# Eight-core graph network kernel: SyncE's loads issued one block later, and more idle-data products on TensorE in the Householder block

## The chip, the cores and the metric

One Trainium2 chip, 8 cores. Each core runs the same program on its own 16 of the 128 samples and shares nothing with the others. The time is device microseconds of the slowest core. The kernel before took 861.34 us (median of 3 runs, 858.86 to 877.36).

## The reference, cut to what matters

Input: x of 128 samples, each 120 nodes by 512 features, and one 120 x 120 adjacency matrix, the same for all samples. What is computed:

```
Ln = dinv * (diag(deg) - A) * dinv          # normalised Laplacian of the adjacency, 120 x 120
_, U = eigh(Ln)                             # its eigenvectors, needed by every sample
h = relu(layernorm(x))
agg = U^T h;  out = relu(agg W1 + b1) W2 + b2;  a non-local attention block on out gives z
x = x + (U z + z)
x = x + graph attention layer of relu(layernorm(x)), with weights W_lang, W_grav, W_V, W_O
```

The eigenvectors stand ahead of nearly everything else, so every core computes them by itself.

## The kernel before, in words

The program is a row of blocks. A block holds one list of instructions for each engine. At the end of a block all five engines, SyncE (SP) among them, wait for each other; only then does the next block begin on any of them.

- Block 1, lines 95 to 177, makes the Laplacian. SP issues the load of the adjacency matrix (L101), then, by `front.sync_start` and `prep.sync_start`, the load of this core's whole x (L1053, 3,840 KB), of W1 (L1054), seventeen loads of other weights (L1185) and the load of W_lang (L1186). GpSimd (POOL) makes constants. VectorE (DVE) and TensorE (PE) need the adjacency alone. The last DVE instruction is the memset at L177.
- Block 2, lines 206 to 400, is the Householder block: it turns the Laplacian into a tridiagonal matrix in 118 steps (`for j in range(STEPS)`), written out one after the other. SP has nothing to do in it. It opens with memsets on DVE (L306 to L311); the last of them lets PE run twenty idle-data products (`warm(20)`, L62: 128 x 256 zeros, written to a bank that nobody reads), and then PE makes the first row (L247).
- A step on PE is: the product for y (L255, waits for the updated matrix and for the column from POOL), p (L259), r (L264), a copy of the matrix into a bank (L267), two idle-data products, the two rank-one updates (L271, L272; they wait for the row u from DVE, L392, and for vn from ScalarE), and three idle-data products. ScalarE (ACT) copies the updated matrix back (L296). DVE makes the next row (L389) and runs some twenty small operations per step. POOL adds to the rotation matrix (L218).
- Block 3, from line 437, finds eigenvalues and vectors of the tridiagonal matrix on DVE. Beside it ACT, PE and POOL normalise x, multiply it by W1 and prepare the weights; here the loads of block 1 are first used (x at L1063). SP issues three more weight loads.
- Block 4 is the two layers over the 16 samples, in four groups of four.

The order of instructions on each engine is the order of the code; no planner moves them around the change. SP is a queue of its own: a load is issued when SP reaches it, and SP is held while the DMA rings are full.

Of the kernel before, what the change touches and what calls it, by code (L numbers as in the profile page):

```python
# [47 lines left out]


WARM_COLUMNS = 256  # L50
WARM_SOLVES, WARM_TAIL, WARM_END, WARM_LAST = 40, 12, 4, 12


# [5 lines left out]
def warm_products(nc, idle, bank, count):  # L59

    for _ in range(count):
        nc.tensor.matmul(bank[:, 0:WARM_COLUMNS], idle[:, 0:P], idle[:, 0:WARM_COLUMNS], start=True, stop=True)  # L62


def eigensolver(nc, outer, ctx, adj, keep, front, prep):
# [29 lines left out]
    with ExitStack() as own:  # L95
        ps_t, ps_d, ps_s = bank("lap_t", own), bank("lap_d", own), bank("lap_s", own)
        block = own.enter_context(nc.Block())

        @block.sync
        def _(sp):  # L100
            sp.dma_start(adj_sb[:, :], adj).then_inc(s_adj, 16)  # L101
            front.sync_start(sp)
            prep.sync_start(sp)

        @block.gpsimd
        def _(pool):
# [99 lines left out]
    with ExitStack() as own:  # L206
        ps_m, ps_y, ps_p, ps_r, ps_w = (bank("hh_" + n, own) for n in ("matrix", "y", "p", "r", "warm"))
        block = own.enter_context(nc.Block())

        @block.gpsimd  # L210
        def _(pool):
            G = nc.gpsimd
            pool.wait_ge(hh["begin"], 1)

            def turn_q(j):

                pool.wait_ge(hh["qm"], j + 1)
                G.tensor_tensor(qt[:, :], qt[:, :], q_add[:, :], ALU.subtract).then_inc(hh["qt"], 1)  # L218

            for j in range(STEPS):  # L220
                n = j + 1

                pool.wait_ge(hh["x"], n)
                G.tensor_tensor(c["alpha"][:, :], rowx[j % 2][:, j + 1:j + 2], nudges[:, N:N + 1], ALU.add)  # L224
                pool.wait_ge(hh["xsum"], n)
                G.tensor_tensor(c["xcol"][:, :], c["xsum"][:, :], nudges[:, j + 1:j + 2], ALU.add).then_inc(hh["xcol"], 1)  # L226

                pool.wait_ge(hh["nbeta"], n)
                pool.wait_ge(hh["xcol"], n)
                G.tensor_tensor(rowx[j % 2][:, j + 1:j + 2], c["alpha"][:, :], c["nbeta"][:, :], ALU.add).then_inc(hh["v0"], 1)  # L230
                if j:
                    turn_q(j - 1)
                pool.wait_ge(hh["vcol"], n)
                pool.wait_ge(hh["rcp"], n)
                G.tensor_tensor(c["vcn"][:, :], vcols[j % 2][:, :], pair_inv[:, 1:2], ALU.mult).then_inc(hh["vcn"], 1)
            turn_q(STEPS - 1)

        @block.tensor
        def _(pe):
            def warm(count):  # L240
                warm_products(nc, idle, ps_w, count)


            pe.wait_ge(hh["begin"], 1)
            warm(20)

            nc.tensor.matmul(ps_y[0:N, 0:N], ident[0:N, 0:1].to_broadcast([N, N]), mat[:, 0:N], start=True, stop=True)\  # L247
                .then_inc(hh["first"], 1)
            for j in range(STEPS):
                n = j + 1  # L250

                if j:
                    pe.wait_ge(hh["mat"], j)
                pe.wait_ge(hh["xcol"], n)
                nc.tensor.matmul(ps_y[0:N, 0:N], c["xcol"][:, 0:1].to_broadcast([N, N]), mat[:, 0:N],  # L255
                                 start=True, stop=True).then_inc(hh["y"], 1)

                pe.wait_ge(hh["vcol"], n)
                nc.tensor.matmul(ps_p[0:N, 0:N], vcols[j % 2][:, 0:1].to_broadcast([N, N]), mat[:, 0:N],  # L259
                                 start=True, stop=True).then_inc(hh["p"], 1)  # L260

                if j:
                    pe.wait_ge(hh["qt"], j)
                nc.tensor.matmul(ps_r[0:N, 0:N], vcols[j % 2][:, 0:1].to_broadcast([N, N]), qt[:, :],  # L264
                                 start=True, stop=True).then_inc(hh["r"], 1)

                nc.tensor.matmul(ps_m[0:N, 0:N], ident[0:N, 0:N], mat[:, 0:N], start=True, stop=False)  # L267
                warm(2)
                pe.wait_ge(hh["u"], n)
                pe.wait_ge(hh["vn"], n)  # L270
                nc.tensor.matmul(ps_m[0:N, 0:N], vn_row[:, :], u_row[:, 0:N], start=False, stop=False)  # L271
                nc.tensor.matmul(ps_m[0:N, 0:N], u_row[:, :], vn_row[:, 0:N], start=False, stop=True).then_inc(hh["upd"], 1)  # L272
                warm(3)
# [163 lines left out]
    with ExitStack() as own:  # L437
# [3 lines left out]
        block = own.enter_context(nc.Block())  # L441
# [563 lines left out]
def build(nc, x, adj, w, out):  # L1005
    with ExitStack() as ctx:
# [29 lines left out]
        with ExitStack() as solver:  # L1036
# [324 lines left out]
            prep.pe, prep.act_minus = prep_pe, act_minus  # L1361
            prep.dve_variance, prep.dve_norm, prep.dve_gate = prep_dve_variance, prep_dve_norm, prep_dve_gate
            eigensolver(nc, ctx, solver, adj, keep, front, prep)

        hid = sb("hid", [HID, N])
# [607 lines left out]
```

## Time and profile before

| | |
|---|---|
| median of 3 runs (lowest, highest) | 861.34 us (858.86, 877.36) |
| profiled execution | 857.9 us |
| span of its slowest core, core 2 | 856.0 us |
| spans of the eight cores | 846.8 to 856.0 us |
| core 2, busy: PE, DVE, ACT, POOL | 732.7, 651.5, 335.3, 201.4 us |
| core 2, Householder block | 27.1 to 361.2 us |
| DMA queue 1 (all loads and stores) | 17.07 MB, 7.9% of 16 engines' span |

PE and DVE are busy for most of the span, but which of them matters changes with the stage: the Householder block is a chain over DVE, PE and ACT, the next block is a chain on DVE, and the last 340 us are PE's. PE's busy share counts idle-data products as work. The profile gives for each stretch the clock that PE was granted, as a share of full speed.

### The profile page before, as it was taken

Reading aid. Unit: us, or ns where it says so; the run is one execution under the profiler, and the core shown is the slowest. Engines: PE = TensorE matmul, PEld = TensorE weight load, DVE = VectorE, ACT = ScalarE, POOL = GpSimd, SP = SyncE. Lnnn points to the kernel's source line nnn. Section 1 sums busy time; section 2 is a strip of 40 time slices with the busy share of each in tenths; the row PEclk is TensorE's granted clock in tenths of the full one; section 3 lists DMA queues with packets and bytes.
Section 4 is the critical chain, followed back from the end, with each engine's and each line's share of the span. In section 5 each row is a group of like instructions: output and inputs, shape, how many; then the busy total and the mean of one; then the engine's idle time right before and its main releaser. Section 6 shows DMA issues by size and latency. Waiting matters only on the chain. (4 is left out here: it accounts for less than half of the span.)

```text
span 856.0 us, 15434 instructions; the slowest of 8 cores (846.8 to 856.0 us)
## 1 busy us (share of the span) xinstructions
PE 732.7 (86%) x3906; PEld 520.0 (61%) x3906; DVE 651.5 (76%) x4408; ACT 335.3 (39%) x1065; POOL 201.4 (24%) x709
## 2 busy tenths in 40 slices
PE   0599999999999999875757458889999999999897
PEld 0367666666677777655543344457765776776485
DVE  1588999999999999898999984764576367547515
ACT  0234444444444444446463202344343334333321
POOL 0244555555444444423120000000000000000000
PEclk9967999999999999987879668999999999999999
DMA  9500000000000000010200003000003000300101
GB/s 170 114 2 2 2 2 2 2 3 2 2 2 2 2 2 2 2 49 2 99 1 0 0 1 92 1 1 1 0 1 93 1 1 1 93 1 1 46 1 47
DMA packets 11219, 18.06 MB, mean 21 GB/s; under 512 B 2441, under 2 KB 3075, under 8 KB 11131
## 3 DMA queue, kind: packets, MB, share of 16 engines
q1 hardware_dynamic: 11131, 17.07, 7.9%
q8 instruction: 32, 0.52, 0.3%
q14 instruction: 56, 0.46, 0.2%
HBM read 13.14 MB, written 3.93 MB: 20 GB/s over the span
## 5 line engine op out<-in xcount | busy, mean ns | idle before, releaser
L62 PE MATMUL hh_warm<-idle 128*128 128x256 bf16 x610 | 111.5, 284 | 20.6 <-DVE junk L311 20.6
L62 PEld LDWEIGHTS hh_warm<-idle 128*128 128x128 bf16 x610 | 52.0, 101 | 38.3 <-DVE junk L311 20.9
L290 ACT ACTIVATE y_scaled<-hh_y,off_and_ab_inv 120x119 f32<-120x119 f32 (+58 forms) x118 | 36.7, 311 | 75.6 <-DVE junk_y L372 75.6
L678 DVE SCALAR_TENSOR_TENSOR pivot_table<-q_inv,fold_noff,pivot_table 120x12 f32<-120x12 f32 (+1 forms) x354 | 64.5, 224 | 0.0
L271 PE MATMUL hh_matrix<-u_row,vn_row 1*120 1x120 f32 x236 | 56.5, 319 | 9.2 <-DVE u_row L392 5.9
L1454 POOL TENSOR_TENSOR rs<-ve,half_power 120x1 f32<-120x1 f32 x16 | 8.8, 548 | 225.2 <-DVE ve L1794 225.2
L675 DVE RECIPROCAL q_inv<-pivot_table 120x12 f32<-120x12 f32 (+1 forms) x354 | 59.6, 209 | 0.1
L271 PEld LDWEIGHTS hh_matrix<-u_row,vn_row 1*120 1x120 f32 x236 | 34.2, 183 | 40.2 <-DVE u_row L392 40.2
L282 ACT ACTIVATE hh_c_norm<-hh_c_s,half_power 120x1 f32<-120x1 f32 x118 | 34.8, 295 | 60.6 <-DVE junk L338 60.6
L255 PE MATMUL hh_y<-mat_a,hh_c_xcol 120*120 120x120 f32 x236 | 55.9, 320 | 1.2 <-POOL hh_c_xcol L226 1.2
L218 POOL TENSOR_TENSOR qt<-qt,q_add 120x120 f32<-120x120 f32 x118 | 52.9, 448 | 15.5 <-ACT q_add L300 8.9
L255 PEld LDWEIGHTS hh_y<-mat_a,hh_c_xcol 120*120 120x120 f32 x236 | 34.9, 187 | 19.0 <-ACT mat_a L296 10.6
L267 PE MATMUL hh_matrix<-mat_a,ident 120*120 120x120 f32 x236 | 45.4, 275 | 0.0
L272 PE MATMUL hh_matrix<-vn_row,u_row 1*120 1x120 f32 x236 | 44.8, 270 | 0.0
L296 ACT ACTIVATE mat_a<-hh_matrix 120x118 f32<-120x118 f32 (+58 forms) x118 | 25.9, 220 | 42.0 <-PE hh_matrix L272 42.0
L300 ACT ACTIVATE q_add<-hh_r,hh_c_vcn 120x120 f32<-120x120 f32 x118 | 41.8, 355 | 0.2
L1658 ACT ACTIVATE prob<-bank,nmax 128x256 f32<-128x256 f32 x64 | 29.4, 472 | 27.5 <-DVE nmax L1766 27.5
L1141 PE MATMUL front_y<-w,front_ht 128*120 128x128 f32 x128 | 23.3, 340 | 19.5 <-ACT y_all L1094 19.1
L1690 ACT ACTIVATE z_t<-bank 128x480 f32<-128x480 f32 x32 | 18.0, 576 | 48.7 <-PE bank L1574 24.1
L224 POOL TENSOR_TENSOR hh_c_alpha<-row_even,nudges 120x1 f32<-120x1 f32 x59 | 22.1, 375 | 62.3 <-DVE row_even L389 35.2
L267 PEld LDWEIGHTS hh_matrix<-mat_a,ident 120*120 120x120 f32 x236 | 35.3, 191 | 0.0
L272 PEld LDWEIGHTS hh_matrix<-vn_row,u_row 1*120 1x120 f32 x236 | 35.0, 187 | 0.0
(459 smaller groups left out, 2082.9 us busy)
## 6 DMA issues: line engine op xcount, KB each, us to landing
front_x<-in_x SPq DMA_DIRECT2D x1, 3840.0 KB, 23.9
x<-in_x SPq DMA_DIRECT2D x16, 240.0 KB, 4.6
out<-x SPq DMA_DIRECT2D x16, 240.0 KB, 2.6
raw<-in_L_gnn_W_lang SPq DMA_DIRECT2D x1, 1024.0 KB, 6.6
raw<-in_L_gnn_W_grav SPq DMA_DIRECT2D x1, 1024.0 KB, 5.4
raw<-in_L_gnn_W_O SPq DMA_DIRECT2D x1, 1024.0 KB, 5.6
raw<-in_L_gnn_W_V SPq DMA_DIRECT2D x1, 1024.0 KB, 7.8
w<-in_L_gnn_W SPq DMA_DIRECT2D x2, 256.0 KB, 24.1
```

Of the source, the lines that this page charges most:

```text
L62: nc.tensor.matmul(bank[:, 0:WARM_COLUMNS], idle[:, 0:P], idle[:, 0:WARM_COLUMNS], start=True, stop=True)
L218: G.tensor_tensor(qt[:, :], qt[:, :], q_add[:, :], ALU.subtract).then_inc(hh["qt"], 1)
L255: nc.tensor.matmul(ps_y[0:N, 0:N], c["xcol"][:, 0:1].to_broadcast([N, N]), mat[:, 0:N], start=True, stop=True).then_inc(hh["y"], 1)
L267: nc.tensor.matmul(ps_m[0:N, 0:N], ident[0:N, 0:N], mat[:, 0:N], start=True, stop=False)
L271: nc.tensor.matmul(ps_m[0:N, 0:N], vn_row[:, :], u_row[:, 0:N], start=False, stop=False)
L272: nc.tensor.matmul(ps_m[0:N, 0:N], u_row[:, :], vn_row[:, 0:N], start=False, stop=True).then_inc(hh["upd"], 1)
L282: A(c["norm"][:, :], c["s2"][:, :], ACT.Sqrt, bias=keep.half_power[0:N, 4:5]).then_inc(hh["norm"], 1)
L290: A(ys[:, rest], ps_y[0:N, rest], ACT.Copy, scale=pair_inv[:, 0:1]).then_inc(hh["ys"], 1)
L300: A(q_add[:, :], ps_r[0:N, 0:N], ACT.Copy, scale=c["vcn"][:, 0:1]).then_inc(hh["qm"], 1)
L675: V.reciprocal(qinv[g][:, 0:per], table[:, i - 1, part[g]]).then_inc(s_inv[g], 1)
L678: V.scalar_tensor_tensor(table[:, i, part[g]], qinv[g][:, 0:per], fold_e2[:, i - 1:i], table[:, i, part[g]], ALU.mult, ALU.add).then_inc(s ...
L1658: ins = A(prob[:, c, :], (bD, bE)[c // 2][:, (c % 2) * MP:(c % 2 + 1) * MP], ACT.Exp, bias=nmax[:, c:c + 1], accum_out=psum_[:, c:c + 1])
```

## The change

Three edits. The loads that SP issued in block 1 behind the adjacency are issued in block 2. Eight idle-data products stand behind the first row's product. In the middle of each of the first 32 steps there are three idle-data products where there were two.

```
+WARM_STEPS = 32
...
         @block.sync                      # block 1
         def _(sp):
             sp.dma_start(adj_sb[:, :], adj).then_inc(s_adj, 16)
-            front.sync_start(sp)
-            prep.sync_start(sp)
...
+        @block.sync                      # block 2, Householder
+        def _(sp):
+            front.sync_start(sp)
+            prep.sync_start(sp)
...
             nc.tensor.matmul(ps_y[0:N, 0:N], ident[0:N, 0:1].to_broadcast([N, N]), mat[:, 0:N], start=True, stop=True)\
                 .then_inc(hh["first"], 1)
+            warm(8)
             for j in range(STEPS):
...
                 nc.tensor.matmul(ps_m[0:N, 0:N], ident[0:N, 0:N], mat[:, 0:N], start=True, stop=False)
-                warm(2)
+                warm(3 if j < WARM_STEPS else 2)
                 pe.wait_ge(hh["u"], n)
```

SP at the border of blocks 1 and 2, before. The branch at L95 ends block 1, the one at L443 opens block 3:

```order
L101 DMA adj_sb<-in_adj 120x120
L1053 DMA front_x<-in_x 120x16x512
L1054 DMA w<-in_L_gnn_W 128x4x128
L1185 DMA w<-in_L_gnn_W 128x512
...
L1186 DMA raw<-in_L_gnn_W_lang 128x4x512
L95 UNCONDITIONAL_BRANCH
L443 UNCONDITIONAL_BRANCH [waits barrier_Pool_Activation_PE_DVE_SP_release]
```

The same place now. The branch at L96 ends block 1, those at L209 and L205 open and end block 2:

```order
L102 DMA adj_sb<-in_adj 120x120
L96 UNCONDITIONAL_BRANCH
L209 UNCONDITIONAL_BRANCH [waits barrier_Pool_Activation_PE_DVE_SP_release]
L1058 DMA front_x<-in_x 120x16x512
L1059 DMA w<-in_L_gnn_W 128x4x128
L1190 DMA w<-in_L_gnn_W 128x512
...
L1191 DMA raw<-in_L_gnn_W_lang 128x4x512
L205 UNCONDITIONAL_BRANCH
```

Twenty loads moved from the end of block 1 to block 2; ahead of the border SP issues the adjacency alone.

PE at the first row and the first step, before (L247 makes the first row, L62 is an idle-data product):

```order
L62 MATMUL hh_warm<-idle 128x256 x19
L247 MATMUL hh_y<-mat_a,ident 120x120
L255 MATMUL hh_y<-mat_a,hh_c_xcol 120x120 [waits hh_xcol]
L259 MATMUL hh_p<-mat_a,v_column_even 120x120 [waits hh_vcol]
L264 MATMUL hh_r<-qt,v_column_even 120x120
L267 MATMUL hh_matrix<-mat_a,ident 120x120
L62 MATMUL hh_warm<-idle 128x256 x2
L271 MATMUL hh_matrix<-u_row,vn_row 120x120 [waits hh_vn,hh_u]
```

And now:

```order
L63 MATMUL hh_warm<-idle 128x256 x19
L251 MATMUL hh_y<-mat_a,ident 120x120
L63 MATMUL hh_warm<-idle 128x256 x8
L260 MATMUL hh_y<-mat_a,hh_c_xcol 120x120 [waits hh_xcol]
L264 MATMUL hh_p<-mat_a,v_column_even 120x120 [waits hh_vcol]
L269 MATMUL hh_r<-qt,v_column_even 120x120
L272 MATMUL hh_matrix<-mat_a,ident 120x120
L63 MATMUL hh_warm<-idle 128x256 x3
L276 MATMUL hh_matrix<-u_row,vn_row 120x120 [waits hh_vn,hh_u]
```

Eight products stand ahead of the first y, and three instead of two ahead of the first rank-one update.

## Rows read from the trace of the kernel before

**Rows 1.** Page, core 2: granted PE clock and DMA share in 40 slices of 21.4 us.

```profile
PEclk9967999999999999987879668999999999999999
DMA  9500000000000000010200003000003000300101
```

**Rows 2.** Spans and mean granted PE clock of four of the eight cores.

```profile
core 0: 850.9 us, clock 0.944
core 1: 850.0 us, clock 0.957
core 2: 856.0 us, clock 0.938
core 5: 851.5 us, clock 0.952
```

**Rows 3.** Timeline, core 2, 0 to 29 us: start, duration, engine, line, operation [idle before].

```profile
1.24 0.35 SPq L1053 DMA_DIRECT2D front_x<-in_x  x1
...
8.50 0.16 DVE L177 MEMSET noff_row<- 120x120 f32 x1
...
26.23 0.43 SPq L1186 DMA_DIRECT2D raw<-in_L_gnn_W_lang  x1
...
27.14 0.16 DVE L306 MEMSET u_row<- 1x120 f32 x1 [18.49 <-PEq L95]
```

**Rows 4.** Timeline, core 5, 8 to 29 us.

```profile
8.63 0.16 DVE L177 MEMSET noff_row<- 120x120 f32 x1
...
28.20 0.16 DVE L306 MEMSET u_row<- 1x120 f32 x1 [19.41 <-PEq L95]
```

**Rows 5.** Timeline, core 2, the border of blocks 2 and 3.

```profile
360.76 0.44 POOL L218 TENSOR_TENSOR qt<-qt,q_add 120x120 f32<-120x120 f32 x1 [1.95 <-ACT q_add L300]
...
361.53 0.63 ACT L1063 ACTIVATE front_squares<-front_x 120x512 f32<-120x512 f32 x1 [0.85 <-PEq L206]
```

**Rows 6.** DMA issues: count, KB each, median us from issue to landing.

```profile
front_x<-in_x SPq DMA_DIRECT2D x1, 3840.0 KB, 23.9
...
w<-in_L_gnn_W SPq DMA_DIRECT2D x2, 256.0 KB, 24.1
```

**Rows 7.** PE in stretches of core 2: length, busy (matmuls), granted clock, DMA share, GB/s.

```profile
41.00:51.00 10.00, 8.06 (x53) 1.00 0.01 3
51.00:75.00 24.00, 23.80 (x106) 0.50 0.01 1
```

**Rows 8.** The same, core 1.

```profile
41.00:51.00 10.00, 8.09 (x53) 1.00 0.01 3
```

**Rows 9.** The same, core 4.

```profile
41.00:51.00 10.00, 8.34 (x54) 1.00 0.01 3
```

**Rows 10.** First rank-one update, core 2: ns min/median/max, first and last start.

```profile
L271 PE MATMUL hh_matrix<-u_row,vn_row x236: 263/358/552, 35.2 to 359.7; 1*120 1x120 f32 x118
```

**Rows 11.** The same, core 1.

```profile
L271 PE MATMUL hh_matrix<-u_row,vn_row x236: 263/310/358, 36.5 to 355.4; 1*120 1x120 f32 x118
```

**Rows 12.** Timeline, core 2, idle-data products and updates of an early step, full clock.

```profile
39.06 0.50 PE L62 MATMUL hh_warm<-idle 128*128 128x256 bf16 x3
...
40.76 0.38 PE L62 MATMUL hh_warm<-idle 128*128 128x256 bf16 x2
...
41.67 0.46 PE L271 MATMUL hh_matrix<-u_row,vn_row 1*120 1x120 f32 x2 [0.53 <-DVE u_row L392]
```

**Rows 13.** Timeline, core 2, the same place some thirty steps later.

```profile
125.60 0.39 PE L62 MATMUL hh_warm<-idle 128*128 128x256 bf16 x2
125.76 0.29 DVE L392 SCALAR_TENSOR_TENSOR u_row<-row_odd,hh_c_nh,hh_p 1x90 f32<-1x90 f32 x1
...
126.11 0.28 PEld L271 LDWEIGHTS hh_matrix<-u_row,vn_row 1*120 1x120 f32 x2 [0.40 <-DVE u_row L392]
```

**Rows 14.** Timeline, core 6, idle-data products of its first step, half clock.

```profile
36.88 0.63 PE L62 MATMUL hh_warm<-idle 128*128 128x256 bf16 x2
...
38.53 0.82 PE L62 MATMUL hh_warm<-idle 128*128 128x256 bf16 x3
```

**Rows 15.** Timeline, core 2, the first y.

```profile
31.36 0.37 PE L247 MATMUL hh_y<-mat_a,ident 120*120 120x120 f32 x2
...
32.91 0.47 PE L255 MATMUL hh_y<-mat_a,hh_c_xcol 120*120 120x120 f32 x2 [1.17 <-POOL hh_c_xcol L226]
```

**Rows 16.** Timeline, core 2, a DVE instruction behind a gap without a wait.

```profile
47.81 0.34 DVE L389 SCALAR_TENSOR_TENSOR row_odd<-row_even,hh_c_nt,y_scaled 120x115 f32<-120x115 f32 x1 [0.29 <-issue]
```

More of the change, by code:

```diff
@@ L50 @@
 WARM_COLUMNS = 256
+WARM_STEPS = 32
 WARM_SOLVES, WARM_TAIL, WARM_END, WARM_LAST = 40, 12, 4, 12
@@ L101, in _ @@
             sp.dma_start(adj_sb[:, :], adj).then_inc(s_adj, 16)
-            front.sync_start(sp)
-            prep.sync_start(sp)
         @block.gpsimd
@@ L208, in eigensolver, with _ @@
         block = own.enter_context(nc.Block())
+        @block.sync
+        def _(sp):
+            front.sync_start(sp)
+            prep.sync_start(sp)
         @block.gpsimd
@@ L248, in _ @@
                 .then_inc(hh["first"], 1)
+            warm(8)
             for j in range(STEPS):
@@ L267, in _ @@
                 nc.tensor.matmul(ps_m[0:N, 0:N], ident[0:N, 0:N], mat[:, 0:N], start=True, stop=False)
-                warm(2)
+                warm(3 if j < WARM_STEPS else 2)
                 pe.wait_ge(hh["u"], n)
```

## The prediction, written before the changed kernel ran

> **What bounds the kernel now.** I read the page's slices first. DMA is busy in the first slice and a half, and PE's clock has a dip in slices 3 and 4, about 43 to 86 us [rows 1]. Then the list of cores, since the slowest sets the time: core 2 with 856.0 us stands 4.5 us above core 5 and 6.0 us above core 1; cores 0 and 2 have the lowest mean clocks [rows 2]. Then the timeline from the start. DVE's last work of block 1 ends at 8.66 us, its first of block 2 begins at 27.14, and the release comes 0.48 us after the end of SP's last issue, 26.66 us [rows 3]. Nothing on DVE, PE, ACT or POOL runs between. So what ends last at this border is SP, which is held while x fills its queue: x was issued at 1.24 us and landed 23.9 us later [rows 3, 6]. Last I read the stretches of PE around the dip. From 51 to 75 us core 2 ran at half clock (1.2 of 2.4 GHz) and PE was busy for 23.80 of 24 us, while at full clock before it was busy for 8.06 of 10 [rows 7]: in the dip PE is the bound, elsewhere it has gaps and waits for DVE's row u [rows 12, 13].
>
> **The sum.** The profiled execution took 857.9 us, 1.9 above core 2's span; the median of the runs is 3.4 above it, the fastest run 1.0.
>
> *Edit 1, SP's twenty loads move into block 2.* In block 1 SP then has the adjacency alone, so DVE's memset, which ends at 8.66 us, is last. The release behind it: 0.48 us as behind SP [rows 3]; at the next border, where POOL is last (end 361.20), ACT starts after 0.33 [rows 5]. I take 0.48, as it is the border in question. Core 2 begins block 2 at 9.14 instead of 27.14: **18.0 us earlier**. Core 5: memset ends at 8.79, 0.44 by its own border, begin at 9.2 instead of 28.20: **19.0 us earlier** [rows 4]. What the loads cost at their new place: x is issued at about 9.2 us and, by its 23.9 us, lands at about 33; the last issue is at about 9.2 + 26.2 - 1.2 = 34 us. The first reader of x is ACT's L1063 at 361.5 now [rows 5], 343 then, so some 300 us cover the loads, and nothing in block 2 reads them. SP reaches the end of block 2 long before the others. So I put the loads at 0. What lies bare if this cover fails is the rival "code behind x" below.
>
> The moved x runs beside the first seven or so steps. In the trace of before, x runs beside block 1's DVE and PE work and ends beside the first row; no Householder step ran under a full DMA load, so this price is bounded: nothing from below, and from above the 0.29 us that DVE once lost without a wait [rows 16], times seven steps, 2 us. I take 0, since no engine instruction of block 1 or of block 2's opening waits for DMA but the adjacency's readers.
>
> *Edit 2, eight idle-data products behind the first row.* One more product of a group costs 0.50 - 0.38 = 0.12 us at full clock [rows 12], and 0.82 - 0.63 = 0.19 at half clock [rows 14]. Eight are 1.0 or 1.5 us. PE sat idle for 1.17 us there, waiting for the column from POOL [rows 15]. At full clock they are hidden; a core still at half clock loses about 0.4 us, once. I take 0, as core 2 rose to full clock during its twenty products.
>
> *Edit 3, the third product in the middle of 32 steps.* In an early step the two products end at 41.14 and the update begins at 41.67: 0.53 us idle, and 0.12 fits [rows 12]. Some thirty steps later they end at 125.99, a third would end at 126.11, and the update's weights load at 126.11, 0.06 us after u is done at 126.05 [rows 13]. It just fits: 0 from below, 32 x 0.12 = 3.8 us from above. I take 0. Behind the waiting update on PE are the second update and the three closing products, and ACT's copy of the matrix waits for them, so any overrun would go straight into the step.
>
> *What edits 2 and 3 do to the clock.* Between the first and the last update core 2 took 359.7 - 35.2 = 324.5 us, core 1 355.4 - 36.5 = 318.9 [rows 10, 11]. The dip cost **5.6 us**. Ahead of it PE was busy for 8.06 of 10 us on core 2, for 8.09 on core 1, which did not fall, and for 8.34 on core 4, which did not either [rows 7 to 9]. A step issues 17 matmul passes with its five idle-data products, so 53 passes are 3.1 steps, and a third product in each adds 3.1 x 0.12 = 0.37 us: 8.4 of 10, above core 4's figure. So I take the dip as gone: -5.6 on core 2, nothing on core 5. Bounds: 0 and -5.6. [...] The Trainium skill (TensorE: Matmul & The Clock Gate, part 1) says that the throttled state is the default and that activity releases it. By that rule added products can only help; the trace agrees in the order of cores 2 and 4, and not in that of cores 1 and 2.
>
> **Sum.** Core 2: 856.0 - 18.0 - 5.6 = 832.4. Core 5: 851.5 - 19.0 = 832.5, and it becomes the slowest. With the 1.9 us around the span, 834.4. The timed runs shown lay 1.0 to 3.4 above the profiled execution; I add 1.6 and forecast **836 us**.
>
> **Rivals.**
>
> *The fall stays.* One core in eight still falls to half clock for six steps; 106 passes are 6.2 of them [rows 7]. The third product then costs 6 x 0.19 = 1.1 us, since PE is the bound. 856.0 - 18.0 + 1.1 + 1.9 + 1.6 = 842.6 us. For it: two of eight cores fell before, with figures like a core that did not. Against it: the added 0.37 us in 10.
>
> *The third product is not hidden.* Ends of matmuls are modelled, and the margin of the later step is nil [rows 13]. If it costs its full price in all 32 steps: 836 + 3.8 = 840 us.
>
> *Code behind x.* The engines' code is loaded by DMA too; if a piece of it has to wait in line behind x, its engine stops. W1, issued right behind x on SP's queue, took 24.1 us to land [rows 6]; one engine stopped for that long gives 836 + 24.1 = 860 us, no change. Against it: before, the one gap of this kind in the first steps was 0.29 us [rows 16]. The Trainium skill (DMA: Bandwidth & Descriptors, queues, rings and completion order) says that a DMA engine takes turns between its queues, a packet at a time, so that another queue's load does not wait for all of x. By it this rival costs next to nothing; no row here shows a code load under a full queue.
>
> *More work, less clock.* This one ends on the other side. If the fall comes of too much load on the eight cores together, and not of gaps, the added products and the x stream bring half clock for longer, in steps 1 to 32. A low step cost 5.6 / 6.2 = 0.90 us, and 0.19 more with the third product: 1.09. The 23.6 us of gain are gone at 22 such steps; if all 32 are low, 836 + 34.9 = 871 us, slower than before. For it: the fall came during steady work, not behind a long wait. Against it: core 4 with more busy time did not fall.
>
> *The change doesn't do what it says*: were the border held by something else than SP, edit 1 would give nothing. All other engines are idle for 18 us there, so I give this no chance of its own.
>
> **How the numbers follow.** Forecast 0.62; third product bare or a little contention, 0.10; the fall stays, 0.17; code behind x, 0.07; more work, less clock, 0.04. A measurement of this kernel can tell about 2%, or 17 us, from no change: under 844 us is faster. The first two cases are faster (0.70 with small allowance for runs); "the fall stays" gives 842.6 and counts half, 0.07. Faster 0.77, within 2% 0.20, slower by more 0.03 (a long low stretch beyond step 32, or two mishaps at once). The range: from below, all cores like core 1, 850.0 - 18.5, with 1.9 and no more added, is 833.4, and 2 us for a release of 0.33 and for what other clock changes later in the kernel can give, 831; from above, the case with the fall at 842.6 and a second core's late low stretch, 847. It leaves out the last two cases, 0.11, and some of the scatter.
>
> **What would show each step.** DVE's first memset of block 2 at 9.1 us, with SP's issue of x behind it. Householder's first row at 13 to 14 us. No new waits beside x: step lengths of 2.9 to 3.2 us from the start. PE's clock at 1.00 in all cores from about 15 us to the end of the block; a stretch of 0.50 there proves the fall. Idle time ahead of L276 of about 0.4 us in early steps and near nil in step 32, with u's end still ahead of the update. 118 steps in about 319 us on every core. The prediction is wrong if the border is still held, if gaps without a wait grow on an engine while x is loading, or if the steps get longer by about 0.1 us.

## The result and the profile after

The changed kernel took 854.33 us (median of 15 runs, 845.3 to 857.51), the kernel before, measured beside it, 867.49 us (15 runs, 856.59 to 877.5). The ratio is 0.9873, 95% interval 0.9827 to 0.992: about 11 us faster, within the 2% that count as no change. Medians here and below are of all runs; the ratios compare only runs of either kernel in which neither die (cores 0 to 3, cores 4 to 7) lagged the other, so where the two part, the median counts more. The forecast of 836 us, range 831 to 847, was wrong; three of the 15 runs (845.3, 846.59 and 846.68) lie inside the range, near its upper end.

The slowest core is again where the list of cores must be read first. Each row is a core, its time from the first to the last instruction, and its mean granted clock:

```profile
core 0: 851.6 us, clock 0.917
core 1: 852.4 us, clock 0.923
core 2: 830.8 us, clock 0.951
core 3: 834.2 us, clock 0.947
core 4: 849.4 us, clock 0.920
core 5: 851.7 us, clock 0.917
core 6: 844.8 us, clock 0.927
core 7: 844.8 us, clock 0.931
```

Cores 2 and 3 end where the forecast put all of them (832.5). The other six end 12 to 20 us later, at lower clocks, and they come as neighbours: 0 with 1, 4 with 5, 6 with 7 alike to 2.3 us. Before, the four shown lay between 850.0 and 856.0 [rows 2].

First the part that worked. The timeline of core 1 from the start of the Householder block (start, duration, engine, line, operation; in brackets the idle time before it and what ended it):

```profile
8.41 0.16 DVE L176 MEMSET noff_row<- 120x120 f32 x1
9.06 0.35 SPq L1058 DMA_DIRECT2D front_x<-in_x  x1
9.14 0.16 DVE L311 MEMSET u_row<- 1x120 f32 x1 [0.58 <-PEq L96]
9.86 4.07 PE L63 MATMUL hh_warm<-idle 128*128 128x256 bf16 x20 [2.70 <-DVE junk L316]
...
13.77 0.37 PE L251 MATMUL hh_y<-mat_a,ident 120*120 120x120 f32 x2
13.98 1.04 PE L63 MATMUL hh_warm<-idle 128*128 128x256 bf16 x8
```

DVE begins the block at 9.14 us where it had begun at 27.14 on core 2 [rows 3], and x is issued beside it. The eight new products run from 13.98 to 15.02 us, before POOL has the column. The updates (L276 now) run from 17.6 to 336.3 us, 318.7 us, as on core 1 before (318.9) [rows 11]; on all eight cores it is 318.6 to 319.3 us.

Then what went wrong. The page's slices of the granted clock on the slowest core, core 1:

```profile
PEclk9999999999999999878896689888888889999999
```

No dip is left in slices 3 and 4, where [rows 1] had one, but slices 26 to 33, in block 4, show 8 for 9. The stretches of PE there (busy time, matmuls in brackets, granted clock, DMA share, GB/s), first core 0, then core 2 of the same execution:

```profile
core 0: us, PE busy (x), PEclk, DMA share, GB/s
430.00:546.00 116.00, 81.76 (x318) 0.85 0.06 18
546.00:706.00 160.00, 159.42 (x655) 0.81 0.05 13
706.00:830.00 124.00, 116.98 (x550) 0.99 0.08 25
```

```profile
core 2: us, PE busy (x), PEclk, DMA share, GB/s
430.00:546.00 116.00, 82.97 (x323) 0.88 0.06 18
546.00:706.00 160.00, 156.06 (x739) 1.00 0.05 16
706.00:830.00 124.00, 113.56 (x554) 0.99 0.09 29
```

For 160 us core 0's clock is neither of the two levels of the rows of before, but 0.81 of the full 2.4 GHz; PE is busy all the time and gets through 655 matmuls where core 2 does 739. Core 0 is about 20 us late by it. The clock records have this as one piece of 159.8 us on cores 0 and 1, from 546.3 and 546.5 us, and of 158.7 us on cores 4 and 5. On cores 6 and 7 it begins at 430.6 and 430.4, in block 3, which is not always bound by PE, and ends at 590, with pieces at half clock inside; it costs them 12 to 15 us. I call such a stretch a **hold**. The profile of before has none: its core 0 has clock 1.00 over the same stretch.

### The profile page after: what moved, and what is told of

Its sections match the earlier page's. It is cut to its first block and busy times, and to the rows that moved or that the text cites. A ratio compares the mean times of both kernels' runs of the same rounds, so it can differ in the third digit from the quotient of the medians.

```text
span 852.4 us, 15514 instructions; the slowest of 8 cores (830.8 to 852.4 us)
## 1 busy us (share of the span) xinstructions
PE 750.0 (88%) x3946; PEld 532.0 (62%) x3946; DVE 651.5 (76%) x4408; ACT 335.8 (39%) x1065; POOL 202.0 (24%) x709
## 5 line engine op out<-in xcount | busy, mean ns | idle before, releaser
L63 PEld LDWEIGHTS hh_warm<-idle 128*128 128x128 bf16 x650 | 55.0, 99 | 20.0 <-DVE junk L316 3.0
L276 PE MATMUL hh_matrix<-u_row,vn_row 1*120 1x120 f32 x236 | 54.6, 310 | 6.8 <-DVE u_row L397 4.6
L276 PEld LDWEIGHTS hh_matrix<-u_row,vn_row 1*120 1x120 f32 x236 | 33.0, 176 | 36.9 <-DVE u_row L397 36.9
L1695 ACT ACTIVATE z_t<-bank 128x480 f32<-128x480 f32 x32 | 18.0, 577 | 54.8 <-PE bank L1551 27.3
L1539 PE MATMUL bank<-prob_t,gt 128*120 128x512 f32 x64 | 33.3, 646 | 2.0 <-issue 1.5
L1579 PEld LDWEIGHTS bank<-z_t,ht_full 128*120 128x120 f32 x256 | 32.1, 200 | 4.1 <-issue 3.4
L1146 PEld LDWEIGHTS front_y<-w,front_ht 128*120 128x120 f32 x128 | 19.1, 225 | 24.2 <-issue 23.6
```

Source lines behind the costliest of these rows:

```text
L1539: last = nc.tensor.matmul(bB[0:N, :], gts[i % 2][:, mc, :], probt[:, mc, :], start=(mc == 0), stop=(mc == MC - 1))
L1579: last = nc.tensor.matmul(bk[0:N, part * N:(part + 1) * N], hf_t[:, e, part, :], zz[:, e, part, :], start=(e == 0), stop=(e == DC - 1))
```

## How holds were counted

A hold shows without a trace too: the two cores of a pair (0 and 1, 2 and 3, 4 and 5, 6 and 7) both end more than 8 us above the level of the undisturbed pairs of their kernel. The clocks in the lists agree. Since the slowest core sets the time, one held pair of four spoils a run. For the 15 runs of before beside the first result there is no list of cores. The kernel before was run again beside each group of experiments; the three groups ran on three different chips. Counted over all runs that have lists:

| kernel | held pairs | mean span of the cores of other pairs |
|---|---|---|
| changed, the result above | 39 of 60 | 832.0 |
| before, beside experiments 1 to 4 | 17 of 68 | 852.4 |
| only SP's loads moved | 10 of 28 | 833.8 |
| only the products | 23 of 52 | 851.0 |
| changed, once more | 16 of 24 | 832.2 |
| changed, without the eight | 14 of 28 | 834.1 |
| before, beside experiments 5 to 8 | 21 of 44 | 853.4 |
| before, beside experiments 9 to 11 | 23 of 44 | 853.6 |

So where no hold falls, the change is worth 852.4 - 832.0 = **20.4 us**. The kernel before has holds too: 61 of its 156 pairs, and in 30 of its 39 runs at least one. Beside experiments 1 to 4, on one chip, the changed kernel has more of them, 16 of 24 against 17 of 68. On the other two chips the kernel before comes to 21 and 23 of 44 by itself, so the share depends on more than the kernel, and that the change brings holds is shown on one chip only.

The two medians of the first result are both times of runs with a hold, as an estimate from these lists shows. Runs of before without one took 857.37 to 862.12 us, median 858, and its median of 867.49 is 9.5 above that. Runs of the changed kernel without one are not on record; with the holds at one place taken away (experiment 5) they took 835.3 to 836.9 us, and its median of 854.33 is some 19 above that. Part of the difference is size: in 9 of the 15 runs a pair stood 20 to 24 us over the mean of the undisturbed cores, in the others 11 to 15.

## Experiments 1 to 4: the change taken apart

**Only SP's loads moved** (the eight and the third product left out again):

```
-            warm(8)
-                warm(3 if j < WARM_STEPS else 2)
+                warm(2)
```

> SyncE's loads in the Householder block, no added idle-data product. Theory 1 (the moved loads give their 18 to 19 us; what is missing of the forecast is a granted clock of 0.81 that pairs of cores meet in the last block in both kernels, whatever the edits): undisturbed cores end at 831 to 838 us, half-clock falls early in the Householder block come back on some cores (up to 6 us each), and pairs with the 0.81 stretch end 12 to 22 us later, as often as in the changed kernel; ratio 0.975 to 0.99. Theory 2 (the added idle-data products bring the 0.81 stretch): no or clearly fewer pairs with it, median 840 us or below. Theory 3 (starting 18 us earlier, and so more in step, brings it): as often as in the changed kernel.

Measured: 850.27 us, ratio 0.9828 [0.9754, 0.9903]. By its undisturbed cores it is worth 18.6 us, edit 1's 18.0 to 19.0. No theory fits whole: 10 of 28 held pairs are fewer than the 16 of 24 of the changed kernel beside it, as theory 2 had it, but the median is 850 us and not 840. The falls of the clock in the Householder block are there again. Core 0 of this kernel, then of the changed one:

```profile
18.00:40.00 22.00, 21.82 (x102) 0.55 1.02 199
40.00:60.00 20.00, 18.50 (x118) 1.00 0.04 16
```

```profile
18.00:40.00 22.00, 19.46 (x126) 1.00 0.87 161
40.00:60.00 20.00, 19.03 (x124) 1.00 0.14 54
```

In its profile four cores (0, 2, 5 and 6) had such a fall of 20 to 24 us, and their Householder block took 322 to 323 us instead of 318.6 to 319.3.

**Only the products** (SP's loads back in block 1):

```
+            front.sync_start(sp)
+            prep.sync_start(sp)
...
-        @block.sync
-        def _(sp):
-            front.sync_start(sp)
-            prep.sync_start(sp)
```

> The added idle-data products alone (eight and the third one in 32 steps); the loads stay in block 1. Theory 1: undisturbed cores at 848 to 852 us, as in the kernel before without its early fall; pairs with a 0.81 stretch 12 to 22 us above, as often as before; ratio 0.99 to 1.0. Theory 2: more such pairs than in the kernel before, median at or above its. Theory 3: no more pairs than before.

Measured: 865.66 us, ratio 1.0017 [0.9962, 1.0072]. Undisturbed cores are 1.4 us earlier, and the long falls are gone (3.4 us on one core, 10.2 on another); holds fall in 23 of 52 pairs, more than the 17 of 68 of before, as theory 2 had it.

**The changed kernel once more**, as a control on the same chip:

> The changed kernel unaltered, on the same chip as the two others. All theories: undisturbed cores at 828 to 835 us, the Householder block free of falls. It gives the count of pairs with a 0.81 stretch to which the others are held; 0.98 to 0.99 of the kernel before by the first timing.

Measured: 847.08 us, 0.9826 [0.9765, 0.9887], holds in 16 of 24 pairs. That is the ratio of the kernel with only SP's loads moved (0.9828), and a median 3 us below its 850.27. The block had been expected to be free of falls and was not: in this profile cores 6 and 7 were at half clock for 6.8 and 3.4 us, at 32 us.

**The change without the eight products:**

```
-            warm(8)
```

> The changed kernel without the eight idle-data products behind the first row. Theory 1: as the changed kernel within 2 us on undisturbed cores, no fall early in the Householder block; the eight are hidden in the wait for POOL's column. Theory 2: fewer 0.81 stretches by a little. If the eight hold the clock up, one core or more shows a half-clock stretch in its first steps, 1 to 6 us.

Measured: 849.86 us, 0.9841 [0.9783, 0.9898]; undisturbed cores 834.1. Several cores have a fall of 3.4 us at 19 us and of 3.4 to 6.8 at 32; the long ones are absent. That no core would fall early was wrong; the sentence on the eight holding the clock up came true. In these profiles the long falls are absent with the third products, and the short one at 19 us with the eight. One profile of a kernel proves little here: in that of experiment 5, which has both, core 5 has a fall of 17.1 us at 33 us.

## Where a hold begins

I read the clock records around every beginning in the six profiles. All twelve begin at one of two places. The first, with ten of them, is the fold of the value weights, the first 16 matmul records of `w_t<-wo_full_t,raw` (L1254 before, L1259 after), 7.1 us without a gap at full clock. First the fold on core 1 of the changed kernel, then the stretches of its core 6, held, then of core 2, not held in that execution:

```profile
425.28 7.13 PE L1259 MATMUL w_t<-wo_full_t,raw 128*128 128x512 f32 x16 [0.69 <-ACT wo_full_t L1286]
```

```profile
424.00:430.00 6.00, 5.24 (x18) 0.99 0.00 0
430.00:436.00 6.00, 5.09 (x12) 0.83 0.00 0
```

```profile
424.00:430.00 6.00, 5.31 (x18) 0.50 0.00 1
430.00:436.00 6.00, 6.00 (x13) 0.86 0.00 0
```

In this profile every core's clock falls to half at 415 to 418 us, in PE's quiet time before the fold. On core 6 it was back before the fold began at 426.0, on core 2 only at 431.6, so its fold, from 428.3, ran half way at half clock. All times are counted from a core's own first instruction; the two cores of a held pair show its beginning within 0.3 us of each other, so their counts agree that well. Sorting the 24 pairs of six profiles by this gives a clear table:

| pair | pairs | held at the fold |
|---|---|---|
| both cores at full clock when the fold starts, starts within 1.5 us of each other | 10 | 9 |
| one or both at half clock, or starts 3 us and more apart | 14 | 1 |

The holds begin 4.4 to 6.1 us after the start of the fold (one pair: 4.8 and 9.3). The exception among the ten is cores 4 and 5 of the kernel before. This may also be how the change comes in, by one profile of each kernel. In the profile of before, early falls had put the cores of two pairs 4.1 and 4.9 us apart when they reached the fold, and with only SP's loads moved the four pairs were 3.0 to 4.7 apart. In the four profiles with the third products, in which those falls are absent, 15 of 16 pairs stood within 1.5 us (the other 6.9). Against it stands that the kernel before had 44 of 88 pairs held on the two other chips, without the change; there is no profile of those runs.

The same profiles can be sorted by die. If the own times of all four cores agree as well as those of a held pair, then on each of the eight dies with a hold at the fold at least three of the four cores ran it at full clock together, for 4.2 to 7.7 us. On the four without, this was so for 2.4, 3.1 and 3.5 us, and for 6.6 on the die of the exception, cores 4 to 7 of before. So the table doesn't tell a condition on the pair from one on the die; the hold itself, once there, is the pair's.

The second place is the start of block 4's first full group, where PE waits 3.20 us for hid and the clock then falls to half for 3.4 us. Core 0 of the changed kernel:

```profile
537.51 1.50 PE L1497 MATMUL bank<-w,hid 128*120 128x512 f32 x2 [3.20 <-ACT hid L1653]
```

In the pairs that were caught there (0/1 and 4/5 of the changed kernel) both cores were back at full clock within 1.0 us of each other, at 541.2 to 542.5, and the hold began 4 to 5 us later. Where the two rises lay further apart, or one core had none, no hold followed. That rests on two pairs, and three that were not held had their rises 1.1 to 1.2 us apart.

That was a correlation read after the fact. The rivals: **how much was run before** (more products in the Householder block, more load remembered), and **chance**.

## Experiments 5 to 8: four ways to move the holds

**The fold paced.** PE waits for its own product inside each group of four and for ACT's taking of the first group:

```
+            s_pace, paced = sem("s_pace"), [0]
...
+                        if c == 1:
+                            pe.wait_ge(s_wv, before + 1)
                         for r in range(DC):
                             last = nc.tensor.matmul(bank_[:, :], raw2[:, r, c * P:(c + 1) * P], wo_full[:, r, :],
                                                     start=(r == 0), stop=(r == DC - 1))
+                            if r < DC - 1:
+                                last.then_inc(s_pace, 1)
+                                paced[0] += 1
+                                pe.wait_ge(s_pace, paced[0])
```

> The changed kernel, in which PE waits for its own product to end inside each group of four of the fold of the value weights (w_t<-wo_full_t,raw), and starts the second group only when ACT has taken the first; nothing is left out. Theory 'dense stretch': the 0.81 clock is set off by the first eight products of this fold (16 records back to back, 6.9 us) where both cores of a pair run it at full clock together; broken up by idle time, no core gets a 0.81 piece within 15 us of its start (in the last two kernels with both edits 2 or 3 of the 4 pairs did). The fold becomes 3 to 6 us longer, block 3 at most as much. Pairs may still be caught in block 4, near 546 us. Theory 'how much was run before': 0.81 starts at about the same place, a little later, in about half of the pairs. Theory 'chance': as the changed kernel, 55 of 84 pairs so far over base by more than 8 us.

Measured: 853.3 us, median of eight, against 868.49 beside it, by medians 0.9825; held pairs 6 of 32, in five of the eight runs, and all six stand 17 to 24 us over the mean of the undisturbed cores, the size of the second place; none has the 11 to 15 us of the first. The ratio, 0.9654 [0.9585, 0.9723], rests on the three runs without a held pair, which took 835.29, 835.68 and 836.89 us. So pacing took the holds of the fold away, and by itself it did not bring the median down: the changed kernel had 0.985 of the median of before in the first result and 0.978 in experiment 3. The timeline and stretches of its core 2:

```profile
424.74 4.68 PE L1263 MATMUL w_t<-wo_full_t,raw 128*128 128x512 f32 x8 [0.69 <-ACT wo_full_t L1294]
430.19 4.22 PE L1263 MATMUL w_t<-wo_full_t,raw 128*128 128x512 f32 x7 [0.78 <-ACT wvo_hi L1322]
```

```profile
424.00:430.00 6.00, 4.55 (x9) 1.00 0.00 0
430.00:436.00 6.00, 4.71 (x9) 1.00 0.00 0
436.00:446.00 10.00, 8.70 (x18) 1.00 0.00 1
540.00:550.00 10.00, 9.95 (x40) 0.90 0.00 0
550.00:560.00 10.00, 10.00 (x38) 0.81 0.00 0
```

The fold now has gaps, takes some 3 us more, and stays at full clock; this pair was then caught at 549.6 us, at the second place, 7.6 us after both cores had risen from half clock within 0.3 us of each other. The undisturbed cores (831.8) are no later than those of the changed kernel (832.0, on another chip), and the same holds on one chip for experiments 9 and 11 (830.6 paced, 830.5 not): the gaps lie beside DVE's bisection and cost nothing.

**A quarter of the fold.** One product of each group is left, twelve of the sixteen left out:

```
-                        for r in range(DC):
-                            last = nc.tensor.matmul(bank_[:, :], raw2[:, r, c * P:(c + 1) * P], wo_full[:, r, :],
-                                                    start=(r == 0), stop=(r == DC - 1))
+                        last = nc.tensor.matmul(bank_[:, :], raw2[:, 0, c * P:(c + 1) * P], wo_full[:, 0, :],
+                                                start=True, stop=True)
```

> The changed kernel with the fold of the value weights computed from one quarter of its inner dimension: 4 products in place of 16, the other 12 left out. Theory 'dense stretch': no 0.81 piece begins between 420 and 450 us; undisturbed cores end 0 to 5 us earlier than 832. Holds can be left in block 4 only, so disturbed pairs lose at most 22 us each, and they are fewer than the half of before. Theories 'how much was run before' and 'chance': pieces begin there nevertheless or a few us later, and about half of the pairs are disturbed.

Measured: 836.66 us, 0.9655 [0.9597, 0.9713]; held pairs 3 of 24, in two of six runs, again of 19 to 21 us only. It leaves out most of the fold, so it says where holds begin and is no kernel to use. The same answer as pacing, by another road.

**The third product in all 118 steps:**

```
-WARM_STEPS = 32
+WARM_STEPS = STEPS
```

> The changed kernel with the third idle-data product in all 118 steps of the Householder block in place of 32. Theory 'dense stretch': the share of disturbed pairs stays (about half), 0.81 begins at the same two places; undisturbed cores 832 us (the product hides in early steps; in late steps, which are bound by the chain and have the same gap, it should hide too, 0 to 4 us). Theory 'how much was run before': three times the added products, so clearly more pairs are caught, over 3 in 4, or 0.81 begins earlier, inside the Householder block. The early falls stay away in either.

Measured: 851.61 us, 0.9828 [0.9757, 0.9898]; held pairs 10 of 24, at the fold in its profile (435.7 us, 5 us later as everything is); eight of the ten have the size of the fold's holds and two that of the second place. "How much was run before" falls: with 86 more products the share is below the changed kernel's 55 of 84 and below the 21 of 44 of the kernel before on the same chip. Undisturbed cores are at 837.4, 5.6 us later than those of the paced kernel on this chip, and the Householder block takes 4 us longer, 322.6 to 323.6 us. For the block the expected 0 to 4 us was met at its upper end, 0.05 us for each of 86 products, so the third product hides only in part in late steps; the cores lose some 1.5 us more, and where isn't known.

**The quiet time before the fold filled:** idle-data products behind graphs 7 to 11, so that the clock does not fall at 415 us.

```
                         front.pe_graph(pe, k)
+                        if section == 1 and k > 6:
+                            pe.wait_ge(prep.s_taken, 16)
+                            warm_products(nc, keep.idle, prep.bank[0], 24 if k == 11 else 6)
...
+            prep.s_taken = s_wv
```

> The changed kernel with idle-data products behind the graphs 7 to 11 of block 3 (6 each, 24 behind the last), ahead of the fold, so that PE's quiet 10 us before it, in which every core's clock fell to half at about 415 us, are filled. Theory 'dense stretch at full clock on both cores': no core is at half clock when the fold starts, so nearly all pairs get 0.81 4 to 6 us into it: the profile shows it on 6 to 8 cores, and disturbed pairs are over 3 in 4, max about 846 us each with this hold. Theory 'step up from half clock followed by density': with no fall there is no step, so no 0.81 begins at the fold; pairs are caught in block 4 only. Theory 'chance': about half of the pairs.

Measured: 846.93 us, 0.9782 [0.9723, 0.9841]; in four runs 13 of 16 pairs end at 841 to 846 us. In the profile six cores are held, from 428.7 to 431.2 us. Core 0:

```profile
410.00:424.00 14.00, 10.01 (x77) 1.00 0.00 1
424.00:430.00 6.00, 6.00 (x15) 0.97 0.01 3
430.00:436.00 6.00, 5.09 (x11) 0.81 0.00 0
```

With the clock kept up, holds came in 13 of 16 pairs, all of the fold's size. In the profile the one pair not held, cores 4 and 5, is also the one whose cores start the fold furthest apart, 2.8 us against 1.4 at most. A rise from half clock is therefore not needed at the fold, and "chance" falls: on this one chip, holds of the fold's size came in 8 of 24 pairs with the fold as it was (experiment 7), in 13 of 16 with the quiet time filled, and in 0 of 32 and 0 of 24 with the fold paced or cut.

The Trainium skill (TensorE: Matmul & The Clock Gate, part 1) describes a limiter that takes a whole die to 13/16 of the clock once three of its cores run dense matmuls, and holds it while the load lasts. The level agrees (0.8125 in the records), and a condition of three cores of a die fits the six profiles as well as one on the pair, as said above. The extent does not: here one pair of a die can be held while the other is not (cores 2 and 3 against 0 and 1 above), and the unbroken holds, of 158.5 to 159.8 us, end while the load goes on (rows of core 0 from 706 us, clock 0.99). The measurement decides.

## Experiments 9 to 11: the second place, and a better kernel

Theory for the second place: fill the 3.20 us in which PE waits for hid, so that no core rises from half clock there.

```
-                        pe.wait_ge(L["hid"], n)
                         if not (begun and i == 0):
                             pe.wait_ge(L["gt"], m)
+                        if isinstance(t, int) and t == 1 and i == 0:
+                            warm_products(nc, keep.idle, bB, 24)
+                        pe.wait_ge(L["hid"], n)
```

**With the paced fold, on the changed kernel:**

> The kernel with the paced fold (f1_paced), and 24 idle-data products where PE waits 3.20 us for hid at the start of block 4's first full group, before the stretch in which six pairs of the paced kernel's 32 were caught (0.81 from 549.7 us). Theory 'both cores of a pair step up from half clock within a microsecond into a dense stretch': this fall (about 538 to 542 us) is gone on the cores that had it, so no pair is caught there: 0 of all pairs over 845 us, every run within 838 us, median 835 to 837 us, and the ratio about 0.965 with a narrower spread of all runs. Theory 'dense stretch on both cores is enough' (as at the fold, where filling the quiet time made it worse): pairs are caught at least as often as 6 of 32, from 540 to 550 us. Theory 'chance': 6 of 32.

Measured: **834.96 us** (833.46 to 837.61, 6 runs), the kernel before beside it 869.22, ratio **0.9612 [0.9586, 0.9638]**. No pair of 24 is held, and all cores of the profile lie together:

```profile
core 0: 831.3 us, clock 0.957
core 1: 829.0 us, clock 0.956
core 2: 834.1 us, clock 0.953
core 3: 830.3 us, clock 0.963
core 4: 828.5 us, clock 0.956
core 5: 829.6 us, clock 0.956
core 6: 830.2 us, clock 0.957
core 7: 829.4 us, clock 0.956
```

The 24 products end before hid comes, and the clock stays up:

```profile
538.81 2.79 PE L63 MATMUL bank<-idle 128*128 128x256 bf16 x24
542.18 1.12 PE L1507 MATMUL bank<-w,hid 128*120 128x512 f32 x2 [0.58 <-ACT hid L1663]
```

```profile
540.00:550.00 10.00, 9.12 (x44) 1.00 0.00 1
550.00:560.00 10.00, 9.94 (x50) 1.00 0.00 0
```

**The same without the change's products** (SP's loads moved, paced, filled):

> SyncE's loads moved, no added products in the Householder block (neither the eight nor the third ones), with the paced fold and the 24 idle-data products of block 4. It shows what the products of the change are worth where no core is held at 0.81. By the spans of undisturbed cores so far (833.8 for the move alone, 832.0 for the whole change; slowest of a pair 835.8 against 833.6) this kernel comes out 1 to 4 us slower than g1_paced_filled: some core always has an early fall to half clock of 17 to 24 us and ends at 836 to 840. If no pair is caught, median 838 to 841 us.

Measured: 839.57 us (838.25 to 840.45), 0.966 [0.9634, 0.9686], no pair of 24 held. Edits 2 and 3 together are worth 4.6 us once the holds are away: in the profile core 0 has an early fall from 18.3 us for 27.3 (span 838.0, clock 0.935 in the list of cores), and in each of the six runs one core ends at 836.3 to 838.5 us with a clock of 0.934 to 0.943. Where holds are left, the gain does not show in the ratio: 0.9826 with the two edits and 0.9828 without (experiments 3 and 1). 4.6 us is the size of the 5.6 us that the prediction gave the dip.

**Filled only, the fold as it was:**

> The changed kernel as it is, with only the 24 idle-data products of block 4 added, the fold unpaced. Theory of two places: pairs are caught at the fold as before (0.81 from about 430 us, 12 to 15 us over base, in about half of the pairs), and none begins at 546 us, so no pair stands 20 or more over base; median 846 to 848 us. If the share of pairs 20 us over base stays at the 15 of 60 of the changed kernel, the step from half clock at 541 us is not what sets it off.

Measured: 846.41 us, 0.9741 [0.9715, 0.9766]. 8 of 20 pairs are held, all 12 to 15 us over the mean of the undisturbed cores, so by their size all from the fold; none of the second size, which was 15 of 60 in the changed kernel. In experiments 9 to 11 together none of the 60 pairs that the fold had not caught was held at the second place; in the paced kernel it was 6 of 32. The paced kernel ran on another chip, and the share of second-place holds differs between chips (1 of 24 pairs when the changed kernel ran again, in experiment 3), so that filling removes them is likely and not shown as firmly as pacing is for the fold.

## Why the prediction was wrong, point by point

- *Edit 1, 18.0 to 19.0 us*: right. DVE begins at 9.14; the move alone is worth 18.6 us by undisturbed cores. The loads at their new place cost nothing that shows: the updates span 318.7 us on core 1, beside x, as the 318.9 without it.
- *Edit 2, nothing by itself*: right, the eight products end at 15.02 us, before the column, which POOL has at 15.26. Their small gain is the fall at 19 us that is absent.
- *Edit 3, hidden*: right for its 32 steps. The row on the margin in the later steps [rows 13] was also read rightly: beyond step 32 each costs some 0.05 us.
- *The dip gone, -5.6 us on core 2*: nearly right in size, 4.6 us by experiments 9 and 10, and right for the first profile. It is not gone in every run: core 5 of experiment 5 has one of 17.1 us. A comparison of busy time on three cores, two of which read alike while one fell, was thin support.
- *Sum for core spans, 832.5*: right for the cores without a hold (832.0 on the mean).
- *The step that failed*: from the span of an undisturbed core to the time. The sum took the slowest undisturbed core, plus 1.9, plus 1.6. In place of the 1.6 stand holds at 0.81 in 65% of the pairs, of some 13 or 21 us each; every one of 15 runs had at least one, and the median lies about 20 us above 834.4. Experiment 9 shows that this is the whole gap: with no pair held the changed kernel takes 834.96 us. The profile of before has no trace of holds, but its times do: the three runs shown reach from 858.86 to 877.36 us, and the 1.6 was taken from the 1.0 to 3.4 us of two of them, while the third lay 19.5 us above the profiled execution. Where the lists of cores are on record, 30 of 39 runs of before had a held pair. So the forecast set a sum without holds against a time of before that mostly contains them.
- *Rival "more work, less clock"* was on the right side and in the wrong place: it had half clock in steps 1 to 32. The loss came 300 us and more behind the added products, at another level of the clock, and not from more load (experiment 7). That the products made the two cores of a pair run in step is what the profiles suggest; it is not shown.

What stays open: why pairs and not dies or single cores are held, whether the condition for it lies in the pair or in three cores of the die, why the share of the kernel before was 25% on one chip and about 50% on two others, what ends a hold, the one pair of ten that fulfilled the condition at the fold and was not held, and one at the second place (cores 4 and 5 of the quarter fold, at half clock for 6.8 us and back 0.9 us apart, not held). That being in step is the cause of more holds is read from the table, and no experiment puts two cores out of step on purpose; that wasn't tried, since all cores run one program. It also wasn't tried how the kernel before would do with the paced fold and the filled wait, so how much of the 34 us of the best kernel belongs to holds of before is only estimated: before, free of holds, ends at 852.4 to 853.6 on the mean core, 20 to 23 above the changed one, which leaves some 11 to 14 us.

## What to carry to other kernels

Read the spans and clocks of all cores in every run, not in one profile: runs that scatter by 2% may have a second mechanism in them that hides a gain of 2%. When the clock is held, look at the first microseconds of the hold for a short piece of gapless large matmuls that starts on several cores at once; if it lies beside other work, pacing it with a few waits cost nothing here and ended its holds. But one place paced is not enough while another is left: pacing alone left the median at 853.3 us, filling alone gave 846.41, both together 834.96. Idle-data products raise the clock and may also line the cores up; their 4.6 us showed only when the dense pieces were paced and the wait filled.

## What the hardware showed that I had not expected

- A third granted clock, 0.8125, on both cores of a pair in all nine profiles that show it, which from the first to the last of its pieces lasts 158.5 to 162.8 us, whatever PE does meanwhile (half-clock pieces fall inside them, as on core 6), and then gone.
- It began 4.4 to 6.1 us after the start of 7.1 us of gapless 128x512 fp32 products in nine pairs of ten that ran them in step at full clock. When the products had gaps or were fewer, none of 32 + 24 pairs was held with the size of a hold that begins there.
- Filling a quiet time of PE can do opposite things: before the fold it raised the held pairs to 13 of 16, before block 4's first group there were none of that place left.
